# Scan stage: GpSimd's product of the states with C waits for VectorE's product of B, not for the squares

### Which function is being tuned?

```python
def step(h, inp):
    t, x_t, dt_t, B_t, C_t = inp
    dA = jnp.exp(soft_clamp(dt_t[:, :, None] * A[None], -8.0, 8.0, 0.5))
    h = h * dA + (dt_t * x_t)[:, :, None] * B_t[:, None, :]
    hnorm = jnp.sqrt(jnp.sum(h.astype(jnp.float32) ** 2, axis=(1, 2), keepdims=True))
    scale = jnp.minimum(20.0 / (hnorm + 1e-08), 1.0).astype(h.dtype)
    h = jnp.where(t % 10 == 0, h * scale, h)
    y = jnp.einsum('bdn,bn->bd', h, C_t) + D_param * x_t
    return (h, y)
...
_, ys = jax.lax.scan(step, h0, xs)
```

### What does the change do?

GpSimd's wait in front of each product with C, in groups 1 to 11, is on VectorE's product of B of the same step, the instruction behind the squares, in place of the squares. The last group has no products of B and keeps the wait on the squares.

```diff
                 for n in range(N):
                     m = g * N + n + 2
                     if g:
-                        if m < 2 * CHUNKS:
+                        if g < LAST:
+                            pool.wait_ge(S.dBx, (g + 1) * N + n + 1)
+                        elif m < 2 * CHUNKS:
                             pool.wait_ge(S.sq, m + 1)
                         outputs(g - 1, n)
                     if m < 2 * CHUNKS:
```

### What did one profiled run look like?

The page is one execution under the profiler, slowest core; times in us unless marked ns, Lnnn a source line. Parts: engine busy times, 40 slices in busy tenths (PEclk is TensorE's granted clock), DMA queues, the critical chain, the costliest instruction groups (busy, mean ns, idle before and its releaser), DMA issues. The chain is left out here.

```text
span 1781.6 us, 30974 instructions
## 1 busy us (share of the span) xinstructions
PE 1324.0 (74%) x9787; PEld 892.5 (50%) x9851; DVE 1202.8 (68%) x3117; ACT 981.8 (55%) x2226; POOL 701.7 (39%) x746
## 2 busy tenths in 40 slices
PE   2377877348889988998898998863289888650984
PEld 1144444125566665665666665652156556440874
DVE  5788887567677777687777776732667878540674
ACT  4745554447676767666767677631543443450552
POOL 1367777433333332333333323300422222346465
PEclk9667777769999999999999999986578999755997
DMA  2000000201111111011111110101600000002320
GB/s 55 0 0 1 1 1 1 98 9 29 28 25 26 24 27 25 21 24 29 28 23 28 22 29 19 26 15 62 173 7 4 4 7 4 4 7 96 88 60 15
DMA packets 44496, 50.81 MB, mean 29 GB/s; under 512 B 21025, under 2 KB 32163, under 8 KB 44210
## 3 DMA queue, kind: packets, MB, share of 16 engines
q1 hardware_dynamic: 41554, 42.48, 9.4%
q0 software_dynamic: 2784, 6.35, 1.1%
HBM read 17.15 MB, written 11.97 MB: 16 GB/s over the span
## 5 line engine op out<-in xcount | busy, mean ns | idle before, releaser
L938 ACT ACTIVATE a_prob<-a_psS,a_nmax,a_rc 128x128 f32<-128x128 f32 x512 | 192.2, 456 | 123.5 <-DVE a_nmax L1095 121.2
L1023 POOL TENSOR_TENSOR a_qr<-a_cq,a_sq_rot 128x512 f32<-128x512 f32 x64 | 81.5, 1273 | 336.8 <-DVE a_sq_rot L1070 336.8
L773 PE MATMUL a_psA<-s_wqkv,a_hT 128*128 128x512 f32 x384 | 186.3, 622 | 18.1 <-issue 16.7
L1093 DVE TENSOR_REDUCE a_mraw<-a_psS 128x4 f32<-128x512 f32 x128 | 87.8, 686 | 101.1 <-PE a_psS L791 99.4
L773 PEld LDWEIGHTS a_psA<-s_wqkv,a_hT 128*128 128x128 f32 x384 | 70.1, 196 | 96.2 <-issue 94.4
L427 POOL TENSOR_TENSOR s_root<-s_ss,con_sb 128x4 f32<-128x4 f32 x104 | 104.7, 1007 | 31.6 <-DVE s_ss L384 28.5
L1026 POOL TENSOR_TENSOR a_ck<-a_ck,a_sk_rot 128x512 f32<-128x512 f32 x64 | 81.7, 1277 | 73.0 <-DVE a_sk_rot L1070 73.0
L520 PE MATMUL s_psY<-s_hC,con_sb 128*128 128x320 f32 x208 | 108.4, 624 | 1.2 <-POOL s_hC L434 1.2
L836 PE MATMUL a_psA<-a_v_skew,a_probT 128*64 128x65 f32 x1024 | 85.2, 226 | 30.6 <-issue 25.5
L867 PE MATMUL a_psT<-a_fnT,s_up 128*128 128x512 f32 x192 | 97.9, 634 | 12.3 <-issue 8.3
L474 ACT COPY s_Cs<-s_psC 128x320 f32<-128x320 f32 x104 | 44.2, 425 | 107.7 <-POOL s_hC L434 93.0
(11 more groups left out here) (295 smaller groups left out, 3840.6 us busy)
## 6 DMA issues: line engine op xcount, KB each, us to landing
a_v_skew<-a_v SPq DMA_DIRECT2D x112, 130.0 KB, 2.4
by_expert<-s_pad SPq DMA_DIRECT2D x1, 5050.5 KB, 29.0
e_blk<-by_expert SPq DMA_DIRECT2D x39, 129.5 KB, 2.2
s_wts<-ew SPq DMA_DIRECT2D x8, 515.0 KB, 7.9
a_ft<-y_tok SPq DMA_DIRECT2D x16, 128.0 KB
a_ft<-y_tok SPq DMA_DIRECT2D x16, 127.0 KB
s_wqkv<-wqkv SPq DMA_DIRECT2D x1, 1536.0 KB, 8.4
s_Cs<-s_xc SPq DMA_DIRECT2D x8, 128.0 KB, 2.2
```

The costliest lines, as they stand in the source:

```text
L773: pe.matmul(psA[:, i, :], h, w["wqkv"][:, layer(n), i, :], start=True, stop=True).then_inc(sem, 1)
L938: last = act.activation(prob[:, r, p, :], psS[:, r, p * P:(p + 1) * P], ACT.Exp, bias=nmax[:, r, p:p + 1], scale=rc[:, k % 4, h:h + 1])
L1023: pool.tensor_tensor(qr[:, :], cq[:, :], sq_rot[:, :], ALU.add).then_inc(S.qr, 1)
L1093: step(dve, dve.tensor_reduce(mraw[:, r, :], psS[:, r, :].rearrange("p (h c) -> p h c", h=PAIRS), AX.X, ALU.max, negate=True), S.mraw, 2 * ...
```

### What were the times without the change?

| what | value |
|---|---|
| median of 3 runs | 1779.52 us (1777.81 to 1786.59) |
| the profiled execution's own time | 1783.38 us |
| its span | 1781.6 us |
| busy: TensorE | 1324.0 us (74%) |
| busy: VectorE | 1202.8 us (68%) |
| busy: ScalarE | 981.8 us (55%) |
| busy: GpSimd | 701.7 us (39%) |
| mean granted TensorE clock | 0.869 |
| the scan stage | first clamp at 80.9 us, last product with C at 325.1 us |

### What was predicted before the run?

VectorE was taken to bound each scan-stage step. A cost of 0.43 us in 88 steps, 38 us, less 10 to 12 us absorbed in waits for psB, left 27 us more: 1806 us, range 1793 to 1817.

### Did it help?

Change in run time: +2.1%.

The changed kernel took 1817.56 us (median, 1810.49 to 1822.8) against 1778.66 us (median of four runs of the kernel before, one more than in the table above): ratio 1.0213, 95% interval 1.0190 to 1.0236. It is slower, by 38.9 us between the medians, and lies at the upper edge of the predicted range of 1793 to 1817 us, 0.6 us past it. The profiled execution of it took 1810.49 us (span 1808.7 us), the fastest of its four.

A forecast was written before the change was run, and what follows sets the result against it.

The forecast's parts named there:

- the cause: Scan stage: VectorE instructions with two SBUF inputs stand still while GpSimd streams; its 0.82 us moves beneath clamp and scan.
- shares with GpSimd freely: VectorE's product of B, scan stage: reading PSUM, its 0.49 us is not lengthened by GpSimd's product beside it.
- the clamp ends 0.08 us behind GpSimd: Clamp in the scan stage: it ends only behind GpSimd's product, so 0.99 us after the product of B, not 0.56.
- The rival: Scan stage: clamp and scan reach the port first, GpSimd waits, clamps lose 0.15 us; about 1771 us; faster by over 0.5%: 0.04.
- The step that failed: Scan behind the clamp, groups 1 to 11: every clamp was taken to end behind GpSimd; no scan lengthening was priced, 0 us.
- The 38 us: Product of B's end to clamp's end, groups 1 to 11: 0.43 us more in each of 88 steps.
- The absorbed term: VectorE's waits for psB, 18.6 us: a slower VectorE lets TensorE catch up, absorbing 10 to 12 us.

### Why was the prediction right on the cause and short on the size?

The main cause is shown: VectorE's clamp and scan, each with two SBUF inputs, stand still while GpSimd streams its 128x320 product through SBUF, and the change puts that product under them. They took 27.3 us longer in all (clamps 28.8 to 49.1 us, scans 93.2 to 100.2 us). With GpSimd's product replaced by a power of three columns, as long and as late, the changed kernel took 1776.8 us against 1777.1 us before the change.

**The mechanism.** The prediction said that VectorE's product of B, which reads PSUM, shares with GpSimd freely, and that the clamp ends 0.08 us behind GpSimd. Both held. With its PSUM operand taken from SBUF instead, that product too collided with GpSimd, in the kernel before the change, and the time rose by 1.43%. The Trainium skill, SBUF — State Buffer, section "Who interferes with whom", says that a VectorE instruction with two SBUF inputs contends with a GpSimd instruction that reads SBUF; on this the traces agree (0.21 to 0.80 us for the clamp, 0.89 to 1.39 us for the scan). The Trainium skill, SBUF — State Buffer, section "SBUF: two separate sides", says that whichever of the two starts first gets the shared ports for the whole instruction and the other is blocked. For the clamp the trace agrees: in the 14 steps where it starts 0.06 us ahead of GpSimd it keeps its 0.21 us. For GpSimd no wait shows in these steps: its product starts 0.15 us before the clamp's end and still takes 0.82 us.

**The rival.** The prediction's way to a faster kernel was that clamp and scan reach the port first and GpSimd waits. In 14 steps the clamp does come first; these are steps in which VectorE had waited for `psB`, so that the sums were ready as soon as its product of B was done. But then the scan behind the clamp meets GpSimd's product and takes 1.39 us. GpSimd's product was never stretched (816 ns median before and after), so nothing was won.

**The sum, part by part.** The prediction had 38 us for a clamp that ends later behind the product of B, took off 10 to 12 us for shorter waits for `psB`, and came to 27 us. Summed over the timelines of both kernels, the 88 steps of groups 1 to 11 divide like this (us):

| part of a step | before | after | change | predicted |
|---|---|---|---|---|
| start of the scan to start of the squares | 81.4 | 88.5 | +7.0 | 0 |
| start of the squares to start of the product of B (the waits for `psB` lie here) | 34.4 | 25.0 | -9.5 | -10 to -12 |
| product of B | 43.0 | 42.9 | 0.0 | 0 |
| its end to the end of the next clamp | 41.0 | 77.8 | +36.8 | +38 |
| end of the clamp to start of the scan | 3.2 | 3.2 | 0.0 | 0 |
| sum | 203.1 | 237.4 | +34.3 | +27 |

**The step that failed is the scan, a term that the prediction put at nothing.** It measured 7.0 us: 14 scans of 1.39 us in place of 0.89. The prediction let every clamp end behind GpSimd, after which no scan could meet a product. In the 14 steps where the clamp came first, the scan paid instead. The kernel before had shown the price: in its last group a scan took 1.41 us. The prediction read that scan as lying over two products, but it starts at 318.06 and the first of the two ends at 317.95, so a single product cost it 0.52 us.

**The 38 us came out near the mark in part by luck.** The prediction took one step of the kernel before, with 0.56 us from the end of the product of B to the end of the clamp, as all 88, and had 0.99 us for it after the change, 0.43 us more. In 63 steps the clamp did end 0.96 to 1.05 us behind the product, but in the same steps before the mean was 0.49 us, not 0.56, so each lost 0.50 us. In the 14 steps where the clamp came first this part did not grow at all. At the 11 group boundaries it grew by 0.56 us, since there the clamp waits for GpSimd's product itself, as `h` has two buffers (this wait rose from 0.9 us, 4 times, to 4.7 us, 11 times). Together that is 36.8 us.

**The absorbed term held nearly.** VectorE's waits for `psB` fell from 18.6 to 11.7 us, and the part of the step that they lie in by 9.5 us.

**A wait that grew and did not delay the clamp.** VectorE's waits for the sums in `psS` rose from 9.8 to 23.1 us. The two classes of step can be read in the changed kernel's timeline:

```profile
166.39 0.21 DVE L379 TENSOR_TENSOR s_sq<-s_h 128x32 f32<-128x32 f32 x1
...
166.65 0.64 PE L504 MATMUL s_psS<-s_sq,w_norm_ones 128*128 128x36 f32 x2 [1.68 <-DVE s_sq L379]
...
167.34 0.20 DVE L384 TENSOR_REDUCE s_ss<-s_psS 128x4 f32<-128x36 f32 x1 [0.34 <-PE s_psS L504]
...
172.33 0.21 DVE L379 TENSOR_TENSOR s_sq<-s_h 128x32 f32<-128x32 f32 x1
...
172.60 0.41 PE L504 MATMUL s_psS<-s_sq,w_norm_ones 128*128 128x36 f32 x2 [1.26 <-DVE s_sq L379]
...
173.05 0.20 DVE L384 TENSOR_REDUCE s_ss<-s_psS 128x4 f32<-128x36 f32 x1
```

Where the two matmuls of the sums take 0.64 us, the sums start 0.95 us behind the squares (166.39 to 167.34); where they take 0.41 us, 0.72 us behind (172.33 to 173.05). The slow form is TensorE at 1.2 GHz, the fast one at 2.4: in the kernel before, the steps from 80 to 100 us, with a granted clock of 0.50, all have 0.95. Of 102 steps 36 had sums of 0.6 us before the change and 63 after, and the granted clock of the stage fell:

```profile
80.00:318.00 238.00, 182.19 (x614) 102.00 (x614) 194.95 (x507) 123.13 (x259) 180.66 (x200) 0.72 0.00 1
```

That is the kernel before, windows view, first clamp to last (span, busy time of PE, PEld, DVE, ACT, POOL, granted clock, then the DMA share and GB/s). The changed kernel has 0.63:

```profile
80.00:351.00 271.00, 209.23 (x614) 114.64 (x615) 221.73 (x508) 123.26 (x258) 186.24 (x199) 0.63 0.00 1
```

But of the 63 steps in which the clamp had to wait for GpSimd's product to end, 40 had slow sums and 23 fast ones, and the clamp ended 0.98 us behind the product of B in the first and 1.00 us in the second. Slow sums only made it start later and stand still for less (0.59 us long at 167.45, 0.80 us at 173.16).

**What stays open.** From the first clamp to the last the stage took 236.3 us and then 269.8 us, 33.5 us more: the 34.3 us of groups 1 to 11, and 0.8 us less in the last group. The profiled executions differ by 27.1 us, as the changed kernel spent 0.9 us less before its first clamp and 5.5 us less after its last one started (1464.3 and 1458.9 us). In the profiles of four other variants of the scan stage, with the same code behind it, that rest took 1455 to 1467 us, so it varies by more than 5.5 us by itself. The medians differ by 38.9 us, 5.4 us more than the profiled stage; the runs of the changed kernel spread over 12 us, and the one profiled was the fastest. Where those 5.4 us lie isn't known. That the lower clock follows from the longer stage was not tried: no run changed the clock alone. Across the profiles a longer stage mostly had the lower clock (0.79 in 229.4 us with the power in place of the product, 0.63 in 269.8 us), but the run whose product of B read SBUF had the lowest, 0.61, in 255.6 us.

### What carries over to other kernels?

When GpSimd and VectorE work side by side, look at where VectorE's operands lie, and not only at how long each is busy: put a streaming GpSimd instruction beneath VectorE work that reads PSUM, and away from instructions with two SBUF inputs. The sign in a profile is an instruction of one shape whose longest runs lie far over its shortest (the clamp: 204 to 833 ns) and end 0.08 us behind a GpSimd instruction. When you price such a collision, follow each VectorE instruction that the GpSimd one can reach: if the first slips past it, the next one pays (here the scan, 0.50 us in 14 steps). And a wait that grows in the profile isn't a cost by itself: ask which wait ends last.

### What did the runs show of the hardware that was not expected?

A GpSimd power holds VectorE up not at all, though it is in flight for 0.84 us: in the run with powers in place of the products every scan took 891 to 893 ns, and 84 of them began while a power was in flight. The Trainium skill, SBUF — State Buffer, section "SBUF: two separate sides", says that whoever starts first gets the port pair for the whole instruction. Measured here, the whole span in the record does not block: a power of three columns, which reads its operands from SBUF, let the scan pass. That the ports are held only while data streams would fit, but is not shown. The timeline of that run:

```profile
163.90 0.89 DVE L414 TENSOR_TENSOR_SCAN s_h<-s_dA,s_dBx 128x352 f32<-128x352 f32 x1
...
164.38 1.21 POOL L427 TENSOR_TENSOR s_root<-s_ss,con_sb 128x4 f32<-128x4 f32 x1
```

The other way round the power does come late. This root, a power of four columns, starts in the middle of a scan that ends at 164.79, and ends at 165.59, 0.80 us behind it, in 1.21 us where a root ahead of a scan takes 1.01. So it was with all 83 roots of that run that began under a scan: each ended 0.80 us behind the scan's end. In the changed kernel it is the same for 14 roots: one that starts at 171.51, under the scan that ends at 172.30, ends at 173.09, 0.79 us behind by these rows, and takes 1.58 us. So a GpSimd instruction of four columns can be lengthened by 0.57 us by where it starts.
